# A recommender's two attention layers on one core: a new order of the stages within a period

## The edit

On TensorE, the scores of unit 2b - 2 (layer 1) come ahead of layer 0's values; the layer 1 residual matmul becomes a stage of its own, and for unit 2b - 2 stands ahead of `scores(0, 2b)`, away from its `attend`; `scores(0, 2b + 1)` goes ahead of `residual1`, and `bags` ahead of `attend(0, 2b)`. ScalarE and VectorE get new orders, VectorE with the shift of unit 2b - 1 (layer 1) ahead of a normalisation of layer 0 and with `logit(2b - 3)` later. The gathered halves of a block's rows swap places. ScalarE's ReLU of layer 0 waits for the new residual's semaphore and the values' matmuls.

```diff
@@ -74,7 +74,7 @@
 
 def parts_of(b):
 
-    return ((0, OH_SLOTS),) if b in PRODUCT else ((0, SLOTS // 2), (SLOTS // 2, SLOTS))
+    return ((0, OH_SLOTS),) if b in PRODUCT else ((SLOTS // 2, SLOTS), (0, SLOTS // 2))
 
 
 def first_col(b):
...
@@ -251,6 +251,7 @@
         bank_drained = sem("bank_drained")
         k_spread = sem("k_spread")
         residual_out = sem("residual_out")
+        residual2_out = sem("residual2_out")
 
         scores_out = sem("scores_out")
         max_done = sem("max_done")
...
@@ -431,7 +432,7 @@
                                                     tile_position=(0, h * HALF))
                 last.then_inc(bank_filled, 1)
 
-            def project1(b):
+            def keys_queries1(b):
                 pe.wait_ge(bank_drained, USE["fields", b] + 1)
                 pe.wait_ge(ctns_done, b + 1)
 
...
@@ -446,6 +447,8 @@
                     for h in range(2):
                         nc.tensor.matmul(bank((m, 0, 2 * b + h))[:, :], w1[half(h), i, :], y1[half(h), :],
                                          start=True, stop=True, tile_position=(h * HALF, 0)).then_inc(bank_filled, 1)
+
+            def values1(b):
                 free_banks(("v", 0, 2 * b + 1))
                 pe.sem_inc(pe_gate, 1)
                 for g in range(GROUPS):
...
@@ -496,15 +499,18 @@
                                             start=True, stop=True, tile_position=(0, j * FIELDS))
                 last.then_inc(scores_out, 1)
 
+            def residual2(u):
+                pe.wait_ge(relu_done[0], u + 1)
+                if u > 0:
+                    pe.wait_ge(relu_done[1], u)
+
+                pe.wait_ge(bank_drained, USE["k", 0, min(2 * ((u + 3) // 2), UNITS - 2) + 1] + 1)
+                pe.sem_inc(pe_gate, 1)
+                nc.tensor.matmul(ps_o2[:, :], w2[:, 3, :], y2[u % 2][:, :], start=True,
+                                 stop=False).then_inc(residual2_out, 1)
+
             def attend(n, u):
                 to, values = ((ps_o1[u % 2], v1[u % 4]), (ps_o2, v2[u % 2]))[n]
-                if n == 1:
-                    if u > 0:
-                        pe.wait_ge(relu_done[1], u)
-
-                    pe.wait_ge(bank_drained, USE["k", 0, min(2 * ((u + 3) // 2), UNITS - 2) + 1] + 1)
-                    pe.sem_inc(pe_gate, 1)
-                    nc.tensor.matmul(to[:, :], w2[:, 3, :], y2[u % 2][:, :], start=True, stop=False)
                 pe.wait_ge(bank_drained, USE["v", n, u] + 1)
                 pe.wait_ge(at_spread[n], (u + 1) * GROUP * DMA)
                 pe.sem_inc(pe_gate, 1)
...
@@ -538,34 +544,37 @@
             fields(0)
             for b in range(BLOCKS + 2):
                 if a_block(b):
-                    project1(b)
-                if a_unit(2 * b - 2) and a_block(b):
+                    keys_queries1(b)
+                if a_unit(2 * b - 2):
                     scores(1, 2 * b - 2)
+                if a_block(b):
+                    values1(b)
                 if a_unit(2 * b - 3):
+                    residual2(2 * b - 3)
                     attend(1, 2 * b - 3)
                 if a_unit(2 * b - 1):
                     attend(0, 2 * b - 1)
+                if a_unit(2 * b - 2):
+                    residual2(2 * b - 2)
                 if a_block(b):
                     scores(0, 2 * b)
-                if b == BLOCKS:
-                    scores(1, 2 * b - 2)
                 for w in FILLS.get((b, 0), ()):
                     batch(w)
                 if a_unit(2 * b - 1):
                     project2(2 * b - 1)
                 if a_block(b):
+                    scores(0, 2 * b + 1)
                     residual1(b)
-                    scores(0, 2 * b + 1)
                 if a_unit(2 * b - 2):
                     attend(1, 2 * b - 2)
                 for w in FILLS.get((b, 1), ()):
                     batch(w)
                 if a_unit(2 * b - 1):
                     scores(1, 2 * b - 1)
-                if a_block(b):
-                    attend(0, 2 * b)
                 if b + 1 in PRODUCT:
                     bags(b + 1)
+                if a_block(b):
+                    attend(0, 2 * b)
                 if a_block(b + 1):
                     fields(b + 1)
                 if a_unit(2 * b):
...
@@ -617,7 +626,7 @@
                 y = bank(("fields", b))[:, 0:UNIT * GATHERED].rearrange("p (s f) -> p s f", f=GATHERED)
                 nc.scalar.activation(by_key(y1)[:, :, 0:GATHERED], y, ACT.Copy).then_inc(bank_drained, 1)
 
-            def first_layer(b):
+            def first_keys_queries(b):
 
                 act.wait_ge(bank_filled, USE["k", 0, 2 * b + 1] + 1)
                 if b > 0:
...
@@ -631,6 +640,8 @@
                 for h in range(2):
                     nc.scalar.activation(qt1[h][:, :], bank(("q", 0, 2 * b + h))[:, :], ACT.Identity,
                                          bias=bias[:, 0:1]).then_inc(bank_drained, 1)
+
+            def first_values(b):
                 act.wait_ge(bank_filled, USE["v", 0, 2 * b + 1] + 1)
                 if b >= 2:
                     act.wait_ge(o_out[0], 2 * b - 2)
...
@@ -638,7 +649,7 @@
                     nc.scalar.activation(v1[(2 * b + h) % 4][:, :], bank(("v", 0, 2 * b + h))[:, :],
                                          ACT.Copy).then_inc(bank_drained, 1)
 
-            def second_layer(u):
+            def second_keys(u):
                 act.wait_ge(bank_filled, USE["k", 1, u] + 1)
                 if u > 0:
                     act.wait_ge(scores_out, NTH[1, u - 1] + 1)
...
@@ -647,6 +658,8 @@
                     last = nc.scalar.activation(k_diag2[r, h, :], bank(("k", 1, u))[r, :], ACT.Identity,
                                                 bias=bias[r, 5:6])
                 last.then_inc(bank_drained, 1)
+
+            def second_queries_values(u):
                 act.wait_ge(bank_filled, USE["q", 1, u] + 1)
                 nc.scalar.activation(qt2[:, :], bank(("q", 1, u))[:, :], ACT.Identity,
                                      bias=bias[:, 4:5]).then_inc(bank_drained, 1)
...
@@ -662,8 +675,11 @@
 
             def relu(n, u):
                 act.wait_ge(o_out[n], u + 1)
+
                 if u >= 2:
-                    act.wait_ge((o_out[1], logit_done)[n], u - 1)
+                    act.wait_ge((residual2_out, logit_done)[n], u - 1)
+                if u >= 2 and n == 0:
+                    act.wait_ge(bank_filled, USE["v", 1, u - 2] + 1)
                 nc.scalar.activation((y2, z)[n][u % 2][:, :], (ps_o1[u % 2], ps_o2)[n][:, :], ACT.Relu,
                                      bias=out_bias[:, n:n + 1]).then_inc(relu_done[n], 1)
 
...
@@ -685,41 +701,43 @@
             act.wait_ge(diag_cleared, 4)
             for b in range(BLOCKS + 2):
                 if a_block(b):
-                    first_layer(b)
-                for w in FILLS.get((b, 0), ()):
-                    factors(w)
-                if a_unit(2 * b - 2) and a_block(b):
+                    first_keys_queries(b)
+                    first_values(b)
+                if a_unit(2 * b - 2):
                     exponential(1, 2 * b - 2)
                 if a_unit(2 * b - 3):
                     relu(1, 2 * b - 3)
+                for w in FILLS.get((b, 0), ()):
+                    factors(w)
                 if a_unit(2 * b - 1):
                     relu(0, 2 * b - 1)
-                if b == BLOCKS:
-                    exponential(1, 2 * b - 2)
                 for w in FILLS.get((b, 0), ()):
                     batch(w)
                 if a_block(b):
                     exponential(0, 2 * b)
                 if a_unit(2 * b - 1):
-                    second_layer(2 * b - 1)
+                    second_keys(2 * b - 1)
                 for w in FILLS.get((b, 1), ()):
                     factors(w)
-                if a_block(b):
-                    exponential(0, 2 * b + 1)
+                if a_unit(2 * b - 1):
+                    second_queries_values(2 * b - 1)
+                for w in FILLS.get((b, 1), ()):
+                    batch(w)
                 if a_unit(2 * b - 2):
                     relu(1, 2 * b - 2)
-                for w in FILLS.get((b, 1), ()):
-                    batch(w)
+                if a_block(b):
+                    exponential(0, 2 * b + 1)
+                if b + 1 in PRODUCT:
+                    bags(b + 1)
                 if a_block(b):
                     relu(0, 2 * b)
                 if a_unit(2 * b - 1):
                     exponential(1, 2 * b - 1)
-                if b + 1 in PRODUCT:
-                    bags(b + 1)
                 if a_block(b + 1):
                     fields(b + 1)
                 if a_unit(2 * b):
-                    second_layer(2 * b)
+                    second_keys(2 * b)
+                    second_queries_values(2 * b)
                 if b == BLOCKS:
                     sigmoid_exp(0, EARLY)
             sigmoid_exp(1, LATE)
...
@@ -876,32 +895,30 @@
                     batch(w)
```

(48 more changed lines are left out.)

## The program it belongs to

```python
def _attn_block(y, QW, Qb, KW, Kb, VW, Vb, RW, Rb):
    Q, K, V = ...   # y @ W.T + b, as (b, f, 4, 32)
    Res = y @ RW.T + Rb
    A = softmax(einsum('bqhd,bkhd->bhqk', Q, K))
    O = einsum('bhqk,bkhd->bqhd', A, V).reshape(b, f, 128)
    return relu(O + Res)

onehot_fields = xx[onehot_i] * onehot_x[..., None]
mh_fields = (xx[mh_i] * mh_x[..., None]).sum(axis=2)
ctns_fields = ctns[..., None] * xy
y = concatenate([onehot_fields, mh_fields, ctns_fields], axis=1)
y = _attn_block(y, QW1, ...)
y = _attn_block(y, QW2, ...)
out = sigmoid(y.reshape(1024, -1) @ logitW.T + logitb)
```

## Where the time went without the edit

| | |
|---|---|
| median of 3 runs | 1039.16 us (1033.41 to 1043.34) |
| profiled execution: its own time, its span | 1037.86 us, 1035.4 us |
| PE (TensorE matmul) busy | 891.1 us, 86% |
| DVE (VectorE) busy | 754.0 us, 73% |
| ACT (ScalarE) busy | 706.0 us, 68% |
| POOL (GpSimd) busy | 665.3 us, 64% |
| granted TensorE clock, mean | 0.96 |
| chain that ended last | PE 38%, DVE 26%, DMA 12%, SPq 10%, issue 8%, ACT 5% |

### One profiled run, no edit

The page is one execution under the profiler, slowest core; times in us unless marked ns, Lnnn a source line. Parts: engine busy times, 40 slices in busy tenths (PEclk is TensorE's granted clock), DMA queues, the critical chain, the costliest instruction groups (busy, mean ns, idle before and its releaser), DMA issues.

```text
span 1035.4 us, 35904 instructions
## 1 busy us (share of the span) xinstructions
PE 891.1 (86%) x14992; PEld 636.8 (62%) x14992; DVE 754.0 (73%) x1258; ACT 706.0 (68%) x1455; POOL 665.3 (64%) x664
## 2 busy tenths in 40 slices
PE   4588988988998888998898899889889988988985
PEld 4567655656765566765575676567556665756753
DVE  5467677688857868868768876886887877688563
ACT  5355877677576766787667668776785777677652
POOL 6777777777777737767776776777777677700000
PEclk9988999999999999999899999999999999999995
DMA  9343363434435332433335343443434344332210
GB/s 204 78 53 73 79 85 81 90 79 71 90 72 93 85 64 63 89 83 83 78 79 83 72 91 72 85 95 76 84 82 87 72 81 88 78 67 55 60 44 21
DMA packets 56326, 81.92 MB, mean 79 GB/s; under 512 B 22184, under 2 KB 22696, under 8 KB 56168
## 3 DMA queue, kind: packets, MB, share of 16 engines
q1 hardware_dynamic: 33304, 54.61, 18.8%
q0 software_dynamic: 21120, 21.67, 17.9%
q10 hardware_dynamic: 1744, 3.35, 1.0%
HBM read 29.21 MB, written 0.00 MB: 28 GB/s over the span
## 4 chain that ended last, share of the span: by engine, by line
PE 38%; DVE 26%; DMA 12%; SPq 10%; issue 8%; ACT 5%; ACTq 1%
DMA k_diag<-kt 8%; PE bank L401 7%; PE ps_s L494 7%; PE bank L474 6%; SPq L312 5%; SPq L321 5%; PE bank L387 5%; PE ps_o L515 4%; DVE probs L818 3%; DVE row_sum L814 3%; DVE row_max L803 3%; DVE turned L825 3%; PE bank L480 3%; DMA table<-in_table 2%; DVE rows L770 2%
## 5 line engine op out<-in xcount | busy, mean ns | idle before, releaser
L368 POOL DMA_INDIRECT rows<-in_xx,idx_all x660 | 665.1, 1008 | 243.4 <-issue 197.8
L803 DVE TENSOR_REDUCE row_max<-ps_s 128x16 f32<-128x512 f32 x128 | 86.6, 676 | 202.6 <-PE ps_s L494 202.4
L647 ACT ACTIVATE k_diag<-bank,bias 32x512 f32<-32x512 f32 x256 | 172.9, 675 | 12.0 <-PE bank L474 9.0
L494 PE MATMUL ps_s<-k_diag,qt 128*32 128x128 f32 x4096 | 142.0, 280 | 40.7 <-DMA k_diag<-kt 40.7
L515 PE MATMUL ps_o<-at_diag,v 128*32 128x128 f32 x4096 | 137.4, 282 | 36.1 <-issue 35.9
L515 PEld LDWEIGHTS ps_o<-at_diag,v 128*32 128x32 f32 x4096 | 113.1, 113 | 89.8 <-issue 89.7
L494 PEld LDWEIGHTS ps_s<-k_diag,qt 128*32 128x32 f32 x4096 | 108.6, 112 | 79.2 <-issue 73.0
L604 ACT ACTIVATE weight<-bank 128x392 f32<-128x392 f32 x192 | 83.6, 496 | 84.9 <-PE bank L387 79.3
L474 PE MATMUL bank<-y,w 128*128 128x512 f32 x256 | 131.3, 637 | 0.9 <-ACT y L667 0.9
L387 PE MATMUL bank<-chunk_hot,place_hot 64*128 64x98 f32 x1536 | 115.6, 303 | 17.2 <-ACT chunk_hot L594 17.2
L661 ACT ACTIVATE probs<-probs 128x512 f32<-128x512 f32 x128 | 81.5, 636 | 68.0 <-DVE probs L807 64.9
(11 more groups left out here) (64 smaller groups left out, 1060.9 us busy)
## 6 DMA issues: line engine op xcount, KB each, us to landing
at_diag<-turned SPq DMA_DIRECT2D x512, 64.0 KB
k_diag<-kt SPq DMA_DIRECT2D x128, 128.0 KB
rows<-in_xx,idx_all POOLq DMA_INDIRECT x660
table<-in_table ACTq DMA_DIRECT2D x7, 448.0 KB, 15.6
ctns_b<-in_ctns SPq DMA_DIRECT2D x16, 160.0 KB
x_all<-in_x SPq DMA_DIRECT2D x1, 330.0 KB, 6.3
idx_all<-in_idx SPq DMA_DIRECT2D x1, 310.0 KB, 5.4
w<-in_w SPq DMA_DIRECT2D x2, 128.0 KB, 5.8
```

Source lines behind the costliest of these rows:

```text
L368: pool.indirect_dma_start(rows[b % ROW_BUFS][:, t, :], None, a["xx"], bass.IndirectOffsetOnAxis(ap=idx_all[:, at:at + 1].bitcast(U32), axi ...
L494: last = nc.tensor.matmul(ps_s[j * FIELDS:(j + 1) * FIELDS, g * HD:(g + 1) * HD], queries[:, own], keys[:, :, own], start=True, stop=True, ...
L647: last = nc.scalar.activation(k_diag2[r, h, :], bank(("k", 1, u))[r, :], ACT.Identity, bias=bias[r, 5:6])
L803: nc.vector.tensor_reduce(row_max[k % 2][:, :], by_key(ps_s), AX.X, ALU.max).then_inc(max_done, 1)
```

## On the chip

The edit saved 2.8% of the run time.

| | before | changed |
|---|---|---|
| median, four runs of each | 1038.93 us (1033.41 to 1043.34) | 1007.69 us (1005.10 to 1011.76) |
| profiled execution: its own time, its span | 1037.86 us, 1035.4 us | 1005.1 us, 1002.9 us |
| PE busy, idle (span less busy) | 891.1, 144.3 us | 883.7, 119.2 us |
| ACT busy, DVE busy | 706.0, 754.0 us | 707.2, 756.1 us |
| mean granted TensorE clock | 0.96 | 0.975 |

The ratio is 0.9722, with a 95% interval of 0.9669 to 0.9774: faster by 2.8%. Executions of one kernel fall into a faster and a slower state, and every ratio in this document compares the faster ones alone, while a time in us is the median of all. The work is the same on every engine. Of the 32.5 us between the two spans, TensorE's idle time gives 25.1 us and its busy time 7.4 us.

The account below looks back on a forecast made before the run. The prediction took TensorE as nearest bound, working 719.9 of 810 us, with VectorE and ScalarE deciding when its short waits end. It summed 1039 - 32 - 22 + 27 = 1012 us, range 985 to 1042 us.

Parts of the forecast that it names:

- two savings: On TensorE's waits: about 32 us off ahead of layer 0's scores, and 22 us off for the drained layer 1 keys.
- half given back: Waits for probabilities or for the ReLU, from ScalarE's added work and `bags` delaying `attend(0, 2b)`: 27 us back.
- The filled wait for the spread keys: TensorE ahead of layer 0's scores: residual of unit 2b - 2 takes nearly all the 40.7 us wait, about 32 us off.
- has its inputs by then: Residual of unit 2b - 2 ahead of layer 0's scores: its inputs are ready there, so 1.3 us fits each block's wait.
- The early shift: VectorE's shift of unit 2b - 1 first: TensorE's 1.50 us keys wait goes in many periods, 0.7 us for 32, 22 us.

## Review

### Why the prediction was right, and which of its steps were not

The forecast of 1012 us (985 to 1042) held the measured 1007.69 us, and the sign and size of the gain were right. Its sum was made of two savings taken to be separate, less a half given back. The net came out, the separate terms did not: the savings of waits added up to 54 us as forecast (54.3 us), but of other terms, and 7.4 us of the gain are of a kind that the forecast didn't have. That the net was this close is in part luck, and the range reached past the time before.

**The main cause.** The kernel took 0.972 of its time before because the new orders of the three engines fit each other. TensorE's new order alone took 1.013 of the time before, the new ScalarE and VectorE orders alone 1.0065, both together 0.972. TensorE's order fills its wait for layer 0's spread keys; ScalarE's and VectorE's have the inputs of what TensorE now does earlier ready in time. With TensorE's order alone it waited 20.4 us at the early residual and 32.3 us for the batch product's factors; in the changed kernel these are 1.0 and 13.3 us. Three moves that only bring these inputs sooner took the kernel from 1.013 to 0.997. The rest of the gain, 2.5 points, wasn't split further; taking VectorE's whole order back costs 2.2 points, ScalarE's 1.4.

**The filled wait for the spread keys (forecast: 32 us off, of 40.7 us).** The forecast was that the residual of layer 1, two matmuls moved ahead of layer 0's scores, would run while TensorE waits there anyway, and has its inputs by then. The mechanism was right inside the changed kernel: with the residual put back the wait was 58.7 us, with it 28.4 us, so it fills 30.3 us, and the time rose from 0.972 to 0.990 of before. Against the kernel before the wait shrank by only 12.3 us, since TensorE now arrives sooner at that place by what it no longer waits for elsewhere. The size was a little high too: the two matmuls take 1.13 us there and not 1.3, and a shorter wait gives no more than itself, so that the waits of the kernel before allow 27.9 us at most. And the step "has its inputs by then" failed for the kernel it was argued from: with the residual moved alone, it waited 16.8 us for the ReLU that empties its bank and the kernel took 1.024 of the time before. With ScalarE's ReLU ahead of the factors (one of the three moves) the wait at the early residual went from 20.4 to 2.1 us.

**The early shift (forecast: 22 us off).** The forecast was that, with VectorE's shift (maximum and subtraction) for unit 2b - 1 ahead of a normalisation, ScalarE's exponential, the copy of the fields and the layer 1 keys behind it come sooner, and TensorE's wait for those drained keys goes. The chain was read rightly: ScalarE's 3.03 us of idle time, the late copy of the fields and the 1.50 us wait for the drained keys are gone, 26.5 + 7.2 us in all. But this wait is hardly worth time. With the shift alone put back, 26.6 us of it returned, but TensorE's idle time rose by 9.6 us only, and the kernel took 1010.95 us, 0.979 of before (0.976 to 0.983) against 0.972 (0.967 to 0.977), some 7 us by ratios whose intervals overlap. With the shift alone moved, the kernel took 1.025 of the time before, because TensorE then stood 71.7 instead of 35.9 us ahead of `attend`; that used up the saved wait, idle time rose by 4.0 us in all, and the slower clock behind such waits cost 13.7 us more. The mis-sized term is this one: 22 us forecast, some 7 us measured. Why TensorE is early there is read from the trace only: `attend` follows VectorE's transpose for unit 2b - 1, which stands behind a normalisation and a logit, whichever of shift and normalisation comes first; the changed kernel moves the logit behind it, and that move wasn't tried by itself.

In the kernel before, ScalarE's exponential (590.29) waited for the shift while the copy behind it was ready to go: the products that fill its bank had ended at 588.07 us.

```profile
587.31 0.76 PE L428 MATMUL bank<-bag_sum,rows 128*64 128x32 f32 x20
...
590.83 0.45 ACT L618 ACTIVATE y<-bank 128x352 f32<-128x352 f32 x1
```

By the Trainium skill, "TensorE: Matmul & The Clock Gate", section "Architectural detail", ScalarE and VectorE take their queues strictly in order; the trace agrees for ScalarE, with 3.03 us of idle time ahead of that exponential and the copy only behind it.

**The half given back (forecast: 27 us).** Half of both savings was taken to come back as waits for probabilities or for the ReLU, because ScalarE has more to do ahead of layer 0's exponential and the bags delay an `attend`. The size came out, the place only in part. The waits that fell on TensorE make 54.3 us (26.5 for the drained keys, 12.3 for the spread keys, 7.2 for the copied fields, 4.4 for the table at the start, 3.9 for the factors), and 25.1 us of idle time is what is left of that: 13.7 us came back ahead of `attend`, 9.7 us ahead of the batch product, whose bank ScalarE empties later, and 5.8 us in small pieces. ScalarE's later exponential did show, as VectorE's wait for it, from 33.4 to 73.4 us, but VectorE also waited 82 us less for scores. What the bags ahead of `attend`, the scores ahead of the values and the swapped halves of the gathered rows do by themselves wasn't tried.

**What was left out: the clock.** The forecast counted waits in their own length. In these runs a wait of TensorE can cost more. With the residual put back the span grew by 24.7 us, of which 7.0 us were idle time and 17.7 us slower matmuls; with the shift alone moved it was 4.0 and 13.7 us. In the trace of the kernel with the residual put back, a product that took 1.98 us in one place took 3.78 us some 3 us after a wait of 3.42 us. In the changed kernel 7.4 of the 32.5 us saved are of this kind. They go with the early residual: in the profiled executions the granted clock was 0.965 to 0.984 in the seven kernels that have it and 0.946 to 0.964 in the four that don't, and moved alone it raised the clock from 0.960 to 0.973 and took 8.9 us off TensorE's busy time, while its idle time rose by 24.3 us. Over all executions the two overlap (0.955 to 0.973 with the residual moved alone, 0.947 to 0.969 for the kernel before on the same chip).

By the Trainium skill, "TensorE: Matmul & The Clock Gate", Part 1, the engine's clock is gated to half its rate when the engine has been idle, and activity releases it. The trace agrees: the granted clock was 0.59 over the 3.1 us that follow the 4.66 us wait in the kernel with the shift alone moved, and 1.00 in a busy stretch some 10 us later.

### What to carry to other kernels

In a software pipeline whose engines each run a fixed order, an order is one design across all engines: a stage moved earlier may pay only if what feeds it and what frees its buffer is moved on the other engines too, and a trial of one part alone can point the wrong way (here 1.3% and 2.4% slower, where the whole is 2.8% faster). The length of one group of waits is no price, since 26 us of waits came back for 0.7% of the time. Where the matmuls are the same, split the difference of two spans into TensorE's idle and its busy time: the second part is the clock. Compare several executions, as the granted clock of one kernel ran from 0.950 to 0.968 over ten of them.

### What the runs showed of the hardware

That the clock can outweigh the wait was not expected. Four stretches, as busy time by engine, granted clock, DMA share and GB/s: of the kernel before, the 64 matmuls of `attend` behind 2.62 us of idle time and the same work without it,

```profile
570.10:572.10 2.00, 1.94 (x40) 1.97 (x44) 1.47 (x3) 0.00 (x0) 1.40 (x2) 0.53 0.67 130
...
599.70:601.70 2.00, 1.99 (x65) 1.69 (x64) 1.67 (x4) 1.53 (x3) 1.54 (x2) 1.00 0.62 190
```

and of the kernel with the shift alone moved, behind 4.66 us of idle time and a later busy stretch.

```profile
577.90:581.00 3.10, 3.07 (x68) 3.10 (x72) 0.00 (x0) 0.69 (x1) 2.49 (x3) 0.59 0.21 47
588.80:590.00 1.20, 1.20 (x35) 0.92 (x35) 1.20 (x3) 1.20 (x6) 0.90 (x2) 1.00 0.33 75
```

The first number is the window, then come the length, PE, PEld, DVE, ACT and POOL with their instructions. In the first stretch the 2.4 GHz clock was at its lower level, 1.2 GHz: 2.0 us held 40 matmul records, where 65 fit at the higher one. The length of the wait alone doesn't decide it: in the kernel with the residual put back, one `attend` behind 2.54 us of idle time ran its 64 matmuls in the usual 1.95 us, and in the changed kernel one behind 1.84 us took 3.61 us.

```profile
554.63 1.95 PE L521 MATMUL ps_o<-at_diag,v 128*32 128x128 f32 x64 [2.54 <-issue]
...
550.35 3.61 PE L521 MATMUL ps_o<-at_diag,v 128*32 128x128 f32 x64 [1.84 <-issue]
```
